# Table loads of ScalarE written by hand in a graph-network kernel

### What does this kernel compute?

```python
def _gat_conv(x, src, dst, num_nodes, W, a_s, a_d, heads, out_ch):
    ...
    m = jax.ops.segment_max(e, dst, num_segments=num_nodes)
    w = jnp.exp(e - m[dst])
    denom = jax.ops.segment_sum(w, dst, num_segments=num_nodes)
    ...

# the point transformer's MLP over the edges
d = jax.nn.gelu(layer_norm(x @ Wd1 + bd1, g1, b1), approximate=False)
d = jax.nn.gelu(layer_norm(d @ Wd2 + bd2, g2, b2), approximate=False)

x = _layernorm(x + block(x, ...), axis=-1)     # four times
```

### What does the change do?

The kernel loads the table sets itself. Three sets are named: one with exponential and logarithm, one with gelu, one with the square root. The first is loaded after the setup's square root and again behind each batch's gelus; the gelu set is loaded ahead of each batch's gelus; the square-root set ahead of the square roots of the norms, with the first set again behind them where exponentials follow.

```diff
+        EXP_LN, GELU, SQRT = "natural_log_exp_and_others", "gelu_and_others", "sqrt_and_others"
...
         def mlp_gelus(act, kind, it, i):

+            act.preload_act_table_set(GELU)
             layers = batch_layers(it, i)
             for m in layers:
                 b, k = mlp_group(it, m), m % 2
...
                     .then_inc(sem("mlp_gelus"), 1)
+            act.preload_act_table_set(EXP_LN)
...
         def sqrt_act(act, kind, q, tag):
+            if tag == "norm" or (kind in ("tc2", "pt") and q == 0):
+                act.preload_act_table_set(SQRT)
             if tag == "std":
...
                 sqrt_act(act, kind, q, "std")
+            if kind == "gat2" or (kind == "tc2" and q == P - 1):
+                act.preload_act_table_set(EXP_LN)
...
         def setup_act(act):
             load_inputs(act)
+            act.preload_act_table_set(SQRT)
             act.wait_ge(sem("degrees"), 1)
             act.activation(dinv[:, :], st1[0][:, :], ACT.Sqrt).then_inc(sem("degree_root"), 1)
+            act.preload_act_table_set(EXP_LN)
```

### What does the profiler show before the change?

The page is one execution under the profiler, slowest core; times in us unless marked ns, Lnnn a source line. Parts: engine busy times, 40 slices in busy tenths (PEclk is TensorE's granted clock), DMA queues, the critical chain, the costliest instruction groups (busy, mean ns, idle before and its releaser), DMA issues. The chain is left out here.

```text
span 6893.6 us, 102859 instructions
## 1 busy us (share of the span) xinstructions
PE 4878.8 (71%) x23586; PEld 3560.0 (52%) x23586; DVE 4982.3 (72%) x8422; ACT 2629.2 (38%) x4400; POOL 4326.5 (63%) x4380
## 2 busy tenths in 40 slices
PE   1687787855777878637777765777775677777588
PEld 1566666644666666524444443444443445545355
DVE  5666766655667666559999985989987599989711
ACT  0455555543555555423333332333332233333200
POOL 3776666637766666447777757777775577777500
PEclk9676766656777666659999987999997688888799
DMA  5555555525555555327776755667764577767666
GB/s 210 137 141 140 134 136 138 138 66 121 142 139 134 137 137 138 96 64 182 180 181 180 180 146 125 180 173 180 179 173 116 122 189 190 189 185 189 171 220 214
DMA packets 1543547, 1067.59 MB, mean 155 GB/s; under 512 B 746802, under 2 KB 1360184, under 8 KB 1543344
## 3 DMA queue, kind: packets, MB, share of 16 engines
q1 hardware_dynamic: 846236, 486.00, 26.0%
q0 software_dynamic: 140192, 282.81, 17.3%
q10 hardware_dynamic: 556916, 296.64, 14.6%
HBM read 686.65 MB, written 463.12 MB: 167 GB/s over the span
## 5 line engine op out<-in xcount | busy, mean ns | idle before, releaser
L647 POOL DMA_INDIRECT rows<-table,ix x4080 | 4038.1, 990 | 1602.0 <-issue 1225.6
L720 PE MATMUL ps<-cst,den 128*128 128x128 f32 x1224 | 383.1, 332 | 833.1 <-DVE num L872 739.7
L893 ACT ACTIVATE arg<-dl 128x512 f32<-128x512 f32 x510 | 321.4, 630 | 1562.5 <-DVE dl L838 1058.8
L910 ACT ACTIVATE rows<-ps 128x512 f32<-128x512 f32 x1020 | 606.6, 595 | 799.3 <-PE ps L721 795.3
L672 PEld LDWEIGHTS ps<-cst,rows 128*128 128x128 f32 x4896 | 666.6, 203 | 453.2 <-issue 453.2
L797 DVE TENSOR_TENSOR_SCAN ex<-fl,ex,ps 128x512 f32<-128x512 bf16 x510 | 647.0, 1269 | 221.9 <-PE ps L681 221.8
L717 PE MATMUL ps<-cst,den 128*128 128x128 f32 x1632 | 467.1, 381 | 436.5 <-ACT rows L910 297.8
L720 PEld LDWEIGHTS ps<-cst,den 128*128 128x128 f32 x1224 | 196.2, 160 | 1046.8 <-issue 921.1
L672 PE MATMUL ps<-cst,rows 128*128 128x128 f32 x4896 | 735.3, 295 | 0.0
L717 PEld LDWEIGHTS ps<-cst,den 128*128 128x128 f32 x1632 | 362.2, 270 | 619.0 <-issue 352.1
L721 PE MATMUL ps<-cst,num 128*128 128x128 f32 x2040 | 657.4, 334 | 0.0
(11 more groups left out here) (276 smaller groups left out, 9096.1 us busy)
## 6 DMA issues: line engine op xcount, KB each, us to landing
ends<-rows ACTq DMA_DIRECT2D x1020, 256.0 KB
fl<-flags SPq DMA_DIRECT2D x1020, 128.0 KB
xd<-spread SPq DMA_DIRECT2D x1020, 128.0 KB
counts<-M SPq DMA_DIRECT2D x610, 200.0 KB
rows<-table,ix POOLq DMA_INDIRECT x4080
TT<-counts SPq DMA_DIRECT2D x12, 3200.0 KB, 11.1
rows<-counts SPq DMA_DIRECT2D x12, 3200.0 KB, 11.2
spread<-arg SPq DMA_DIRECT2D x51, 512.0 KB, 10.7
```

Source lines behind the costliest of these rows:

```text
L647: pool.indirect_dma_start(out=Gt[s][:, j, h, :], out_offset=None, in_=table[:, :], in_offset=on_axis0(ix[s][:, k:k + 1])) \
L720: pe.transpose(out[:, i, :, 1, :], part, ident)
L910: act.activation(O[s][:, :, 2 * k:2 * k + 2, :], pN[:, :].rearrange("p (j c f) -> p c j f", j=2, c=2), ACT.Copy) \
```

### How long did it take before?

| | |
|---|---|
| time, median of 3 runs (lowest to highest) | 6910.53 us (6904.11 to 6912.34) |
| the profiled execution: its own time, its span | 6895.42 us, 6893.6 us |
| granted TensorE clock, mean over the span | 0.797 of full speed |
| busy share: TensorE / VectorE / ScalarE / GpSimd | 71% / 72% / 38% / 63% |
| automatic table loads on ScalarE | 221: L345 70, L349 70, L387 68, L1139 5, L1244 4, L898 3, L1497 1 |
| 900 to 1300 us, in gat1: TensorE busy, granted clock | 320.35 of 400 us, 0.69 |
| 900 to 1300 us: VectorE / ScalarE / GpSimd busy | 273.38 / 217.15 / 262.26 us |

### What was expected?

ScalarE's burst, behind which TensorE and VectorE wait, was taken to bound the GAT batches: 6,910.5 less 70 x 1.283 = 90 us gives about 6,821 us, with some clock gain likeliest 6,818 us; range 6,768 to 6,852 us.

### Did it help?

New time over old: 0.9832, so faster.

The kernel after takes 6799.11 us (median, 6786.79 to 6804.69) against 6911.43 us before: 112 us less, ratio 0.9832 with a 95% interval of 0.9809 to 0.9855.

What follows compares the result with a forecast made beforehand.

Steps and rivals of the forecast that it cites:

- One load of 1.283 us goes per batch: In ScalarE's burst of the GAT passes: one set for logarithm and exponential removes the second load, 1.283 us per batch.
- The place decides: In the GAT batches: the load stands in ScalarE's burst, and only behind it is the PSUM tile for TensorE's transposes emptied.
- GpSimd does not become the limit: In the GAT batches: GpSimd, which gathers, still waits 5.6 us per batch for indices.
- Both followers, TensorE and VectorE, pass the load on: Behind the burst: TensorE idles 4.7 us and VectorE 3.1 us per batch, both above 1.28 us; 90 us less.
- A higher granted clock would give some us more: TensorE in the GAT passes: a shorter pause may leave a clock above 0.69; likeliest time 6,818 instead of 6,821 us.
- The way to the slower side: TensorE in the GAT batches: clock 0.65 instead of 0.69, 1.9 us more per batch, about 6,950 us; chance of slower 0.04.

### Why was the prediction right, and which of its terms was too small?

The main cause: with exponential and logarithm in one table set, one table load of 1.283 us fell out of each burst of work on ScalarE behind which TensorE and VectorE wait, and TensorE's pause there became 1.34 us shorter (4.74 to 3.40 us). That is 94 us over the 70 batches, of the 112 us that the kernel became faster (6799.11 us, ratio 0.9832, interval 0.9809 to 0.9855). The rest is TensorE's clock: the same 151 matmuls of a batch took 29.56 instead of 29.90 us (granted clock 0.71 instead of 0.70), which by these rows is some 24 us over 70 batches. Together the two make 1.68 us per batch, where 1.63 us were measured (37.51 to 35.88 us).

- One load of 1.283 us goes per batch, 70 in all: right. The trace shows two groups of 70 loads instead of 70, 70 and 68, each load 1,283 ns. The Trainium skill, on its page "ScalarE: Activation LUTs", section "Table sets: the hidden batching unit", has exponential and logarithm in one set, one load instead of two. The trace agrees: neither function has a load of its own after the change. The Trainium skill, on the same page, section "What ACT_TABLE_LOAD costs", puts a drain of about 1,380 ns beside the load for every switch to a different set. The measurement differs, and it decides: before the change the load began 0.02 us after the Square ahead of it, and without it the burst was 1.42 us shorter, the load and 0.14 us of overlap between activations.
- The place decides: right, and shown. With the third load put back in the burst of the changed kernel the time was 6895.41 us, 0.9975 of before; with it put into ScalarE's idle time a step earlier, 6791.01 us, as fast as the change.
- GpSimd does not become the limit: right. Its wait for indices fell from 135.3 to 84.7 us in 900 us, but it is still there.
- Both followers, TensorE and VectorE, pass the load on, 70 x 1.283 = 90 us: right. TensorE's wait fell by 1.34 us per batch and VectorE's by 1.33 us (3.05 to 1.72 us), TensorE's other waits per batch stayed at 2.9 us, and with the load put back into the burst TensorE's pause was 4.74 us again and the mean batch 37.67 us (37.51 before). The load keeps this price at another clock: with TensorE's pause partly filled by 16 useless matmuls, pause and useless matmuls took 4.83 us with three loads and 3.38 us with two.
- A higher granted clock would give some us more: the right mechanism, and the term that was too small. It stood at 3 us, without a row that it was worked out from, and measured some 24 us by TensorE's busy time. In the kernel before, with all three loads left in and only TensorE's pause filled with 16 or 28 useless matmuls (transposes written over again), the granted clock rose from 0.70 to 0.76 and 0.78, and the time fell by 83 and 140 us: the clock was worth about as much as the load, or more.
- The way to the slower side, a granted clock that falls when the pause becomes shorter, did not come about: it rose from 0.70 to 0.71. The prediction had no row that told the one sign from the other, so that the clock helped was luck. In the kernel with the filled pause, taking the third load out did lower the clock, from 0.76 to 0.72, and the batch's own matmuls took 0.7 us longer; there the load's removal brought 46 us.

The level of the clock right behind the pause explains little of the change. In the kernel before it was the lower one in 49 of 49 batches, in the changed kernel the higher one in 27 of 53, in turn. Over the first 18 matmuls behind the pause the lower level costs TensorE 1.1 us (4.00 us where the clock was down from the first one, 2.87 us where it was still up for the first ten). But of two neighbouring batches of the changed kernel the one with the lower level took 35.96 us, only 0.25 us more than the other, and the mean batch before took 37.51 us: most of the gain is there without the higher level behind the pause.

The Trainium skill, on its page "TensorE: Matmul & The Clock Gate", section "HAM oscillation — how this bites in real kernels", tells of a kernel whose waits between tiles let the clock fall so that every tile starts at the lower level, and advises to restructure the loop so that TensorE stays at the higher one. The trace agrees as to the start: behind 4.7 us of pause every batch started at the lower level, behind 1.6 to 1.7 us none did.

What stays open is what sets the clock in the rest of the batch. With the pause filled down to 1.6 and 1.7 us, the clock was up behind every pause both with two loads and with three, but the granted clock of the stretch was 0.72 and 0.78. Open too is the 0.25% by which the changed kernel with three loads was faster than the kernel before; the GAT passes do not show it.

### What carries over to other kernels?

Take the batch of the engine that waits apart into its busy time, the wait at hand and its other waits, before and after: here the wait fell by what the load took from the burst, and the busy time of the same matmuls by another 0.34 us. Do not take the second part for the first, or for nothing: compare the durations of the same matmuls ahead of and behind the pause, and where they are slower behind it, work that nobody needs, put into the pause, can pay too. Two kernels in which the clock is up behind the pause are not yet two kernels at the same clock (0.72 and 0.78 here). And where an engine's instruction must stay, its place counts: a table load in ScalarE's idle time cost nothing, the same load ahead of an awaited eviction 105 us.

### What did the runs show of the hardware?

- The level of the TensorE clock behind a pause of one place went with the pause's length, where in the filled kernels the work ahead of the pause is longer too: the lower one in 49 of 49 batches behind 4.7 us, the higher one in 21 of 52 behind 3.9 us, in 27 of 53 behind 3.4 us, in 26 of 52 behind 3.1 us and in all 104 behind 1.6 and 1.7 us. At one and the same length both levels occur; in the changed kernel, behind 3.4 us, they took turns from batch to batch.
- Useless matmuls made a kernel faster: 28 more transposes per batch, 140 us less, at a granted clock of 0.78 instead of 0.70 (400 to 1300 us).
- A table load of the set that is already loaded takes as long as any other: 1,283 ns, 70 times.
